# K's load on a second queue, K's projection ahead of x's transpose, and two more filler matmuls

## The chip, the cores and the metric

The kernel runs on all 8 cores of one Trainium2 chip, in one launch. Each core handles one half (128 query rows) of one of the four batches; there is no traffic between cores. The time is the device time of the slowest core, in microseconds, median over runs. A profile records one execution; times in it count from the span's start.

## The reference

One cross-attention layer and one FFN with experts, on x of 4 x 256 x 128, in float32:

```
x = x + attn(layernorm(x), ctx, ctx, mask)        # 16 heads of 8, w_q, w_k, w_v, w_o, b_o
x = x + ffn(layernorm(x))
attn: scores = Q K^T / sqrt(8); where mask == 0: -1e9; softmax; times V; times w_o^T, plus b_o
ffn:  gate over 32 experts (sigmoid, best 2 of 4 groups, best 8 experts, weights normalised, x 2.5)
      sum of the chosen silu(x Wg^T) * (x Wu^T) Wd^T, 64 hidden each, plus one shared expert of 128
```

## The kernel before

Every core loads with SP's queue, in this order: x (64 KB), the K pack (258 KB: the context transposed, w_k, w_q and four columns that mark rows of a head), the mask, the V pack (w_v, w_o and the gate's weights), the bias rows, and then the FFN's three weight arrays of 1088 KB each. SP holds those three back until the K pack is in (line 222).

TensorE's order is written out by hand. First it runs seven filler matmuls on constants (`keep_awake(WARM, m_ps)`, line 345), whose result nobody reads. Then come the transpose of the centred x (line 349, `xcT`), K's projection (line 351, waits for the K pack), a transpose that spreads 1/deviation over the columns (line 353, `rstdT`), and x's projection to queries (line 355). ScalarE copies each of the three results out of PSUM, in the order xcT, rstdT, kT (lines 475 to 479). VectorE then places the queries in four steps (`q_placed`, line 539), each of which needs the query projection and rstdT; the first batch of scores (line 290) needs q_placed and kT. After the first four units of scores come the masks (line 280) and V's projection (line 366). From there on the kernel works through 8 units of two heads each: row maximum (VectorE), exponential (ScalarE), transpose (TensorE), copies, product with V; then output projection, second layernorm, gate, and the FFN in six groups.

GpSimd computes the deviation's power (line 245) and side sums. VectorE computes the statistics of x (lines 531 to 534) and the mask's bias (line 536) ahead of placing.

The two projections and all transposes here are float32. The fillers write to a PSUM bank that the kernel uses only much later.

Of the kernel before, what the change touches and what calls it, by code (L numbers as in the profile page):

```python
# [18 lines left out]
ACT = mybir.ActivationFunctionType  # L19
# [29 lines left out]
ROUTED_SCALING = 2.5  # L49
FILL = -3.0e38  # L50
TAKEN = 3.0e38
WARM = 7
BIAS_LATER = (1, 2, 3)


# [9 lines left out]
def build(nc, x, kpack, vpack, rows, mask, wgT, wuT, wdT, out):  # L65
    with ExitStack() as ctx:
        def sb(name, shape, dt=F32):
            return ctx.enter_context(nc.sbuf_tensor(name, shape, dt))
# [4 lines left out]
        def sem(name):  # L73
            return ctx.enter_context(nc.semaphore(name))
# [3 lines left out]
        k_in = sb("k_in", [P, KPACK])  # L78
# [6 lines left out]
        ctxT = k_in[:, CTX0:CTX0 + S]  # L85
        place_rows = k_in[:, PLACE0:PLACE0 + GH]
        wk, wq = k_in[:, WK0:WK0 + P], k_in[:, WQ0:WQ0 + P]
# [15 lines left out]
        kT = sb("kT", [P, S])  # L103
# [31 lines left out]
        m_ps = s_ps[:, S_RING - 1, :]  # L135

        d_x, d_k = sem("loaded_x"), sem("loaded_k")
# [10 lines left out]
        k_ps, kT_ready = sem("k_ps"), sem("kT_ready")  # L148
# [27 lines left out]
        k_place, v_place = t_ps[:, 0, 0:S], t_ps[:, 1, 2 * P:(2 + KC) * P]  # L176
# [10 lines left out]
        def g_place(k):  # L187
            return t_ps[:, k % GATE_RING, 0:FFN_GROUPS[k][1] * P]

        def u_place(k):  # L190
            if k == 0:
                return o_ps[:, 2 * P:3 * P]
            first, count = FFN_GROUPS[k]
            return s_ps[:, first // 4, first % 4 * P:(first % 4 + count) * P]

        def t_bank(u):
            return s_ps[:, u, :] if u in OWN_BANK else t_ps[:, u % (T_RING + 3), :]
# [5 lines left out]
        def s_place(u, i):  # L203

            return s_bank(u)[:, i * S:(i + 1) * S]
# [9 lines left out]
        @block.sync  # L215
        def _(sp):
            sp.dma_start(x_sb[:, :], x).then_inc(d_x, 16)  # L217
            sp.dma_start(k_in[:, :], kpack).then_inc(d_k, 16)
            sp.dma_start(mask_sb[:, :], mask).then_inc(d_mask, 16)
            sp.dma_start(v_in[:, :], vpack).then_inc(d_v, 16)  # L220
            sp.dma_start(row_sb[:, :], rows.partition_broadcast(P)).then_inc(d_rows, 16)
            sp.wait_ge(d_k, 16)
            sp.dma_start(wu_sb[:, :], wuT).then_inc(d_wu, 16)
            sp.dma_start(wg_sb[:, :], wgT).then_inc(d_wg, 16)
            sp.dma_start(wd_sb[:, :, :], wdT).then_inc(d_wd, 16)
            sp.wait_ge(y_ready, 1)
            sp.dma_start(out, y_sb[:, :]).then_inc(stored, 16)
            sp.wait_ge(stored, 16)
# [49 lines left out]
        def _(pe):  # L278
# [61 lines left out]
            def keep_awake(count, bank):  # L340

                for _ in range(count):
                    nc.tensor.matmul(bank[0:ROWS, :], ones[:, 0:ROWS], ones, start=True, stop=True, skip_group_check=True)  # L343

            keep_awake(WARM, m_ps)

            pe.wait_ge(ident_set, 2)
            pe.wait_ge(xc_ready, 1)
            nc.tensor.transpose(xcT_place, xc[:, :], ident).then_inc(xcT_ps, 1)
            pe.wait_ge(d_k, 16)  # L350
            nc.tensor.matmul(k_place, wk, ctxT, start=True, stop=True).then_inc(k_ps, 1)  # L351
            pe.wait_ge(rstd_ready, 1)
            nc.tensor.transpose(rstdT_place, rstd[:, :].broadcast_to([P, P]), ident).then_inc(rstdT_ps, 1)
            pe.wait_ge(xcT_ready, 1)
# [10 lines left out]
            for c in range(KC):  # L365
                last = nc.tensor.matmul(v_place[:, c * P:(c + 1) * P], ctxT[:, c * P:(c + 1) * P], wv,
                                        start=True, stop=True)
# [101 lines left out]
        @block.scalar  # L469
        def _(act):  # L470

            nc.scalar.activation(tiny[:, :], ones[:, 0:1], ACT.Exp)

            act.wait_ge(xcT_ps, 1)
            nc.scalar.activation(xcT[:, :], xcT_place, ACT.Copy).then_inc(xcT_ready, 1)
            act.wait_ge(rstdT_ps, 1)
            nc.scalar.activation(rstdT[:, :], rstdT_place, ACT.Copy).then_inc(rstdT_ready, 1)
            act.wait_ge(k_ps, 1)
            nc.scalar.activation(kT[:, :], k_place, ACT.Copy).then_inc(kT_ready, 1)  # L479

            def exponentials(u):
                act.wait_ge(top_ready, u + 1)
                for i in range(UH):
                    h = UH * u + i
                    slot, r = divmod(h, GH)
                    nc.scalar.activation(prob[:, u, i, :], s_place(u, i),  # L486
                                         ACT.Exp, bias=minus_top[:, h:h + 1],
                                         accum_out=z[:, r, slot:slot + 1]).then_inc(p_ready, 1)

            def turned_copy(u):  # L490
                act.wait_ge(turned, u + 1)
                nc.scalar.activation(probT[:, u, :, :].rearrange("k c q -> k (c q)"), t_bank(u),
                                     ACT.Copy).then_inc(pT_act, 1)

            for u in range(UNITS):
                exponentials(u)
            turned_copy(4)
            turned_copy(6)
            act.wait_ge(zT_ps, 1)
            nc.scalar.activation(zT[:, :], zT_place, ACT.Copy).then_inc(zT_ready, 1)  # L500

            act.wait_ge(x1cT_ps, 1)
            nc.scalar.activation(x1cT[:, :], x1cT_place, ACT.Copy).then_inc(x1cT_ready, 1)

            act.wait_ge(stats2_ready, 1)
            nc.scalar.activation(x1[:, :], m_ps[:, 0:D], ACT.Copy).then_inc(x1_ready, 1)

            act.wait_ge(logit_ready, 1)
            act.wait_ge(minus_rstd2_ready, 1)
            nc.scalar.activation(eneg[:, :], logit_place, ACT.Exp, scale=minus_rstd2[:, :]).then_inc(eneg_ready, 1)  # L510
            nc.scalar.activation(tiny[:, :], ones[:, 0:1], ACT.Silu)

            act.wait_ge(u_ready, UP_ORDER.index(POOL_GROUP) + 1)
            nc.scalar.activation(up_sb[:, :], u_place(POOL_GROUP), ACT.Copy).then_inc(up_copied, 1)
            for k, (_, count) in enumerate(FFN_GROUPS):
                act.wait_ge(g_ready, k + 1)
                nc.scalar.activation(gate[:, k, 0:count * P], g_place(k), ACT.Silu).then_inc(gate_ready, 1)  # L517
# [207 lines left out]
```

## Time and profile before

| what | us |
|---|---|
| median of 3 runs (38.63 to 39.56) | 38.83 |
| profiled execution, whole | 38.87 |
| its span, slowest core (core 5) | 37.1 |
| spans of the eight cores | 34.5 to 37.1 |
| busy on core 5: TensorE, VectorE, ScalarE, GpSimd | 31.9, 21.7, 16.5, 8.3 |
| K pack, issue to landing on core 5 | 4.4 |

The span goes from the first to the last instruction of a core; the whole time has some 1.8 us more around it. The busy shares cover stages of quite different kinds, so what matters for a change in the head is what each instruction there waits for, and in which core.

### The profile page before, as it was taken

How to read it: one execution, taken by the hardware profiler on the slowest of the kernel's cores; microseconds unless marked ns; L12 is line 12 of the kernel's file. 1: busy time of each engine (PE TensorE's matmuls, PEld its weight loads, DVE VectorE, ACT ScalarE, POOL GpSimd, SP SyncE). 2: the span in 40 equal slices, each digit the busy share in tenths (PEclk: the TensorE clock that was granted, in tenths of full speed). 3: DMA queues.
4: the chain of work that ended last, by engine and by line, in shares of the span. 5: the costliest groups of instructions: out<-in, count | busy, mean ns of one | idle time of the engine just before them, and what ended most of it. 6: DMA issues, size and time to landing. Idle time of an engine off the chain costs nothing.

```text
span 37.1 us, 748 instructions; the slowest of 8 cores (34.5 to 37.1 us)
## 1 busy us (share of the span) xinstructions
PE 31.9 (86%) x268; PEld 24.4 (66%) x268; DVE 21.7 (58%) x67; ACT 16.5 (44%) x52; POOL 8.3 (22%) x26
## 2 busy tenths in 40 slices
PE   1999709979999999999999969999999979999500
PEld 1331107638385677696959749999999959999300
DVE  0005203084199999999990352488885788895300
ACT  1940020320039999999990040895406584000000
POOL 3980500887790000000000006000000029100000
PEclk9999999999999999999999999999999999999999
DMA  0069482095999999999510000000000000000010
GB/s 0 8 123 162 102 258 91 9 141 178 328 328 309 375 281 347 281 356 384 244 55 0 0 0 0 0 0 9 18 0 0 0 0 0 0 0 0 0 49 22
DMA packets 1299, 4.14 MB, mean 111 GB/s; under 512 B 144, under 2 KB 784, under 8 KB 912
## 3 DMA queue, kind: packets, MB, share of 16 engines
q1 hardware_dynamic: 1296, 4.10, 37.8%
q8 instruction: 2, 0.03, 0.3%
q14 instruction: 1, 0.01, 0.1%
HBM read 4.03 MB, written 0.07 MB: 110 GB/s over the span
## 4 chain that ended last, share of the span: by engine, by line
PE 51%; DVE 24%; DMA 12%; issue 3%; ACT 2%; SPq 1%; DVEq 0%
DVE minus_top L544 12%; DMA k_in<-in_kpack 12%; PE o_ps L445 10%; PE s_ps L427 10%; PE t_ps L419 10%; DVE probT L550 8%; PE s_ps L290 5%; PE o_ps L332 4%; PE t_ps L351 3%; ACT gate L517 2%; PE t_ps L355 1%; PE s_ps L395 1%; PE t_ps L410 1%; DVE v_wide L564 1%; SPq L217 1%
## 5 line engine op out<-in xcount | busy, mean ns | idle before, releaser
L486 ACT ACTIVATE prob<-s_ps,minus_top 128x256 f32<-128x256 f32 x14 | 6.5, 507 | 3.1 <-DVE minus_top L544 3.1
L544 DVE TENSOR_REDUCE minus_top<-s_ps 128x2 f32<-128x512 f32 x7 | 4.5, 683 | 1.3 <-PE s_ps L290 1.3
L419 PE MATMUL t_ps<-x2T,wg_sb 128*128 128x128 f32 x34 | 4.5, 278 | 0.2 <-ACT gate L517 0.2
L419 PEld LDWEIGHTS t_ps<-x2T,wg_sb 128*128 128x128 f32 x34 | 4.1, 192 | 0.4 <-ACT gate L517 0.4
L290 PE MATMUL s_ps<-kT,q_placed 32*128 32x256 f32 x28 | 4.2, 534 | 0.2 <-DVE q_placed L539 0.2
L445 PE MATMUL o_ps<-wd_sb,hid 128*128 128x128 f32 x34 | 4.0, 275 | 0.0
L427 PE MATMUL s_ps<-x1cT,wu_sb 128*128 128x128 f32 x32 | 3.9, 278 | 0.0
L517 ACT ACTIVATE gate<-t_ps 128x512 f32<-128x512 f32 (+2 forms) x6 | 2.7, 472 | 2.6 <-PE t_ps L419 2.6
L445 PEld LDWEIGHTS o_ps<-wd_sb,hid 128*128 128x128 f32 x34 | 3.9, 192 | 0.0
L343 PE MATMUL s_ps<-const-bfloat16-1.0 128*32 128x512 bf16 x7 | 3.1, 624 | 0.8 <-PEq L717 0.8
L290 PEld LDWEIGHTS s_ps<-kT,q_placed 32*128 32x128 f32 x28 | 2.6, 261 | 1.8 <-ACT kT L479 0.9
L427 PEld LDWEIGHTS s_ps<-x1cT,wu_sb 128*128 128x128 f32 x32 | 3.7, 192 | 0.0
L486 ACT ACTIVATION_READ_ACCUMULATOR prob<-s_ps,minus_top 128x1 f32 x14 | 3.4, 240 | 0.0
L271 POOL TENSOR_TENSOR rstd<-vareps,minus_half 128x1 f32<-128x1 f32 x1 | 0.6, 572 | 11.3 <-DVE vareps L605 11.3
L616 DVE TENSOR_TENSOR hid<-gw_sb,s_ps 128x512 f32<-128x512 f32 (+1 forms) x5 | 2.8, 580 | 0.4 <-POOL gw_sb L275 0.3
L275 POOL TENSOR_TENSOR gw_sb<-gate,up_sb 128x512 f32<-128x512 f32 x1 | 1.3, 1277 | 7.4 <-ACT gate L517 7.4
L280 PE MATMUL s_ps<-bias,identb 128*128 128x512 bf16 x7 | 2.6, 417 | 0.0
L624 DVE TENSOR_TENSOR gw_sb<-s_ps,gate 128x512 f32<-128x512 f32 (+1 forms) x4 | 2.2, 554 | 0.6 <-ACT gate L517 0.6
L305 PE MATMUL t_ps<-ident,prob 128*128 128x128 f32 x16 | 2.5, 280 | 0.0
L343 PEld LDWEIGHTS s_ps<-const-bfloat16-1.0 128*32 128x32 bf16 x7 | 0.9, 133 | 2.2 <-issue 2.2
L305 PEld LDWEIGHTS t_ps<-ident,prob 128*128 128x128 f32 x16 | 1.8, 142 | 0.6 <-issue 0.5
L332 PE MATMUL o_ps<-probT,v_wide 128*32 128x128 f32 x64 | 2.2, 276 | 0.0
(111 smaller groups left out, 48.6 us busy)
## 6 DMA issues: line engine op xcount, KB each, us to landing
wu_sb<-in_wuT SPq DMA_DIRECT2D x1, 1088.0 KB, 7.1
wg_sb<-in_wgT SPq DMA_DIRECT2D x1, 1088.0 KB, 11.4
wd_sb<-in_wdT SPq DMA_DIRECT2D x1, 1088.0 KB, 13.6
k_in<-in_kpack SPq DMA_DIRECT2D x1, 258.0 KB, 4.4
v_in<-in_vpack SPq DMA_DIRECT2D x1, 144.0 KB, 4.4
mask_sb<-in_mask SPq DMA_DIRECT2D x1, 128.0 KB, 4.3
row_sb<-in_rows SPq DMA_DIRECT2D x1, 80.0 KB, 4.1
x_sb<-in_x SPq DMA_DIRECT2D x1, 64.0 KB, 2.3
```

The lines of the kernel that those rows point to most:

```text
L290: last = nc.tensor.matmul(s_place(BATCH * b + j, i), q_placed[rows_of, UH * b + i, :], kT[rows_of, :], start=(i == 0 and BATCH * b + j in ...
L305: last = nc.tensor.transpose(t_place(u, i)[:, c, :], prob[:, u, i, c * P:(c + 1) * P], ident)
L332: last = nc.tensor.matmul(o_ps[ROWS * r:ROWS * (r + 1), 0:P], v_wide[:, c, slot * P + ROWS * r:slot * P + ROWS * (r + 1)], probT[:, u, c, ...
L343: nc.tensor.matmul(bank[0:ROWS, :], ones[:, 0:ROWS], ones, start=True, stop=True, skip_group_check=True)
L419: last = nc.tensor.matmul(g_place(k)[:, i * P:(i + 1) * P], wg_sb[:, (first + i) * P:(first + i + 1) * P], x2T[:, :], start=True, stop=True)
L427: last = nc.tensor.matmul(u_place(k)[:, i * P:(i + 1) * P], wu_sb[:, (first + i) * P:(first + i + 1) * P], (x1cT if k else x2T)[:, :], sta ...
L445: last = nc.tensor.matmul(o_ps[:, 0:D], hid[:, k, i * P:(i + 1) * P], wd_sb[:, first + i, :], start=(k == 0), stop=(k == NFG - 1 and i == ...
L486: nc.scalar.activation(prob[:, u, i, :], s_place(u, i), ACT.Exp, bias=minus_top[:, h:h + 1], accum_out=z[:, r, slot:slot + 1]).then_inc(p_ ...
L517: nc.scalar.activation(gate[:, k, 0:count * P], g_place(k), ACT.Silu).then_inc(gate_ready, 1)
L544: nc.vector.tensor_reduce(minus_top[:, UH * u:UH * (u + 1)], s_bank(u).rearrange("q (i k) -> q i k", k=S), AX.X, ALU.max, negate=True).the ...
L550: nc.vector.tensor_copy(probT[:, u, :, :].rearrange("k c q -> k (c q)"), t_bank(u)).then_inc(pT_dve, 1)
L616: nc.vector.tensor_tensor(hid[:, k, 0:count * P].rearrange("f (i t) -> f i t", t=P), gw_sb[:, k, 0:count * P].rearrange("f (i t) -> f i t" ...
```

## The change

The K pack is issued from ScalarE's queue, as its first instruction. SP no longer waits for it and issues all its other loads in a row. On TensorE one filler is added ahead (eight instead of seven). K's projection moves ahead of x's transpose, and one more filler stands behind x's transpose. On ScalarE the copy of kT moves ahead of that of rstdT. The amount of data, the tiles, and everything behind stay as they are.

```diff
-WARM = 7
+WARM = 8
...
             sp.dma_start(x_sb[:, :], x).then_inc(d_x, 16)
-            sp.dma_start(k_in[:, :], kpack).then_inc(d_k, 16)
             sp.dma_start(mask_sb[:, :], mask).then_inc(d_mask, 16)
             sp.dma_start(v_in[:, :], vpack).then_inc(d_v, 16)
             sp.dma_start(row_sb[:, :], rows.partition_broadcast(P)).then_inc(d_rows, 16)
-            sp.wait_ge(d_k, 16)
             sp.dma_start(wu_sb[:, :], wuT).then_inc(d_wu, 16)
...
             keep_awake(WARM, m_ps)
 
+            pe.wait_ge(d_k, 16)
+            nc.tensor.matmul(k_place, wk, ctxT, start=True, stop=True).then_inc(k_ps, 1)
             pe.wait_ge(ident_set, 2)
             pe.wait_ge(xc_ready, 1)
             nc.tensor.transpose(xcT_place, xc[:, :], ident).then_inc(xcT_ps, 1)
-            pe.wait_ge(d_k, 16)
-            nc.tensor.matmul(k_place, wk, ctxT, start=True, stop=True).then_inc(k_ps, 1)
+            keep_awake(1, m_ps)
             pe.wait_ge(rstd_ready, 1)
             nc.tensor.transpose(rstdT_place, rstd[:, :].broadcast_to([P, P]), ident).then_inc(rstdT_ps, 1)
...
         def _(act):
 
+            act.dma_start(k_in[:, :], kpack).then_inc(d_k, 16)
             nc.scalar.activation(tiny[:, :], ones[:, 0:1], ACT.Exp)
 
             act.wait_ge(xcT_ps, 1)
             nc.scalar.activation(xcT[:, :], xcT_place, ACT.Copy).then_inc(xcT_ready, 1)
+            act.wait_ge(k_ps, 1)
+            nc.scalar.activation(kT[:, :], k_place, ACT.Copy).then_inc(kT_ready, 1)
             act.wait_ge(rstdT_ps, 1)
             nc.scalar.activation(rstdT[:, :], rstdT_place, ACT.Copy).then_inc(rstdT_ready, 1)
-            act.wait_ge(k_ps, 1)
-            nc.scalar.activation(kT[:, :], k_place, ACT.Copy).then_inc(kT_ready, 1)
```

## Rows read from the trace of the kernel before

**Rows 1.** Spans and mean granted clock of the cores.
```profile
core 0: 34.8 us, clock 1.000
...
core 2: 36.7 us, clock 0.954
core 3: 36.1 us, clock 0.996
...
core 5: 37.1 us, clock 0.999
```

**Rows 2.** Chain of waits of core 5: start, length, what.
```profile
1.21 4.37 DMA k_in<-in_kpack
...
7.06 0.44 PE t_ps L355 x2
...
22.64 0.97 PE s_ps L427 x8
```

**Rows 3.** Timeline of core 5, SP's issues: start, length, instruction.
```profile
0.79 0.37 SPq L217 DMA_DIRECT2D x_sb<-in_x  x1
1.21 0.42 SPq L218 DMA_DIRECT2D k_in<-in_kpack  x1
...
2.15 0.43 SPq L220 DMA_DIRECT2D v_in<-in_vpack  x1
...
5.60 0.33 SPq L223 DMA_DIRECT2D wu_sb<-in_wuT  x1
```

**Rows 4.** DMA issues of core 5: size, us from issue to landing.
```profile
wu_sb<-in_wuT SPq DMA_DIRECT2D x1, 1088.0 KB, 7.1
...
k_in<-in_kpack SPq DMA_DIRECT2D x1, 258.0 KB, 4.4
v_in<-in_vpack SPq DMA_DIRECT2D x1, 144.0 KB, 4.4
```

**Rows 5.** Timeline of core 5, the head: start, length, instruction, idle before.
```profile
0.83 3.15 PE L343 MATMUL s_ps<-const-bfloat16-1.0 128*32 128x512 bf16 x7 [0.83 <-PEq L717]
...
4.08 0.45 PE L349 MATMUL t_ps<-ident,xc 128*128 128x128 f32 x1
...
5.62 1.22 PE L351 MATMUL t_ps<-k_in 128*128 128x256 f32 x2 [1.10 <-DMA k_in<-in_kpack]
...
6.64 0.42 PE L353 MATMUL o_ps<-ident,rstd 128*128 128x128 f32 x1
...
7.10 0.28 ACT L477 ACTIVATE rstdT<-o_ps 128x128 f32<-128x128 f32 x1 [2.26 <-PE o_ps L353]
7.27 0.38 ACT L479 ACTIVATE kT<-t_ps 128x256 f32<-128x256 f32 x1
...
7.61 1.12 DVE L539 SCALAR_TENSOR_TENSOR q_placed<-t_ps,k_in,rstdT 128x128 f32<-128x128 f32 x4 [1.31 <-PE t_ps L355]
...
10.64 0.61 PE L366 MATMUL t_ps<-v_in,k_in 128*128 128x128 f32 x4
```

**Rows 6.** Timeline of core 0, the head.
```profile
4.92 0.70 PE L351 MATMUL t_ps<-k_in 128*128 128x256 f32 x2 [0.54 <-DMA k_in<-in_kpack]
...
5.46 0.27 PE L353 MATMUL o_ps<-ident,rstd 128*128 128x128 f32 x1
...
6.08 1.13 DVE L539 SCALAR_TENSOR_TENSOR q_placed<-t_ps,k_in,rstdT 128x128 f32<-128x128 f32 x4 [0.26 <-ACT rstdT L477]
...
8.31 0.61 PE L366 MATMUL t_ps<-v_in,k_in 128*128 128x128 f32 x4
```

**Rows 7.** Timeline of core 3, K's projection.
```profile
4.77 1.22 PE L351 MATMUL t_ps<-k_in 128*128 128x256 f32 x2 [0.39 <-DMA k_in<-in_kpack]
```

**Rows 8.** Core 2 in a stretch: busy per engine, granted clock, DMA share, GB/s.
```profile
7.10:10.40 3.30, 3.30 (x21) 2.01 (x18) 2.03 (x5) 0.89 (x4) 2.04 (x8) 0.50 0.89 206
```

**Rows 9.** Timeline of core 7, K's projection.
```profile
4.07 0.60 PE L351 MATMUL t_ps<-k_in 128*128 128x256 f32 x2
```

**Rows 10.** Core 5 in a stretch: busy per engine, clock, DMA share, GB/s.
```profile
3.00:3.50 0.50, 0.50 (x3) 0.06 (x1) 0.37 (x2) 0.00 (x0) 0.00 (x0) 1.00 1.18 206
```

## The prediction

> **What bounds the kernel now.** I read the spans of all cores first, because the time is that of the slowest one. They run from 34.8 to 37.1 us within one launch [rows 1]: a spread of over 2 us with the same instructions. To find where it arises I compared the start of V's projection (line 366) core by core. Core 0 starts it at 8.31 and ends at 34.8; core 5 starts at 10.64 and ends at 37.1 [rows 1, 5, 6]. From there on both need 26.5 us, and the other six do too, within 0.2. So everything after V's projection is the same length everywhere, and the cores differ in the head alone, which is where the change works.
>
> The chain of waits of core 5 says what the head hangs on: K's pack, issued at 1.21, holds it for 4.37 us, and then comes TensorE's and VectorE's serial work [rows 2]. The first use of FFN weights stands in the same chain at 22.64; the first of these loads, issued at 5.60, needs 7.1 us and is in at 12.7 [rows 2 to 4]. Its hold costs nothing today, and lifting it earns nothing by itself.
>
> The second cause is TensorE's clock. K's projection (line 351) takes 1.22 us in core 5 and 0.70 in core 0 [rows 5, 6], the same matmuls at the two levels, 1.2 and 2.4 GHz. Core 5 had stood idle for 1.10 us in front of it. But the gap alone does not sort the cores: core 3 had only 0.39 us of idleness and still took 1.22 [rows 7]. Core 2 had the high level at K's projection and lost it afterwards: between 7.1 and 10.4 us its granted clock was 0.50, and its span is 36.7 [rows 1, 8]. Four of the eight projected K at the low level (cores 3 and 5 stand in the rows), and core 2 got there later. (In a core's head the column of the granted clock shows 1.00 until the trace's first record of a change; there the level is read from the durations.) That is what the slowest of eight pays for: from K's start to V's start core 5 needs 5.02 us, core 0 3.39 [rows 5, 6].
>
> **K's landing.** The issue moves from SP's second place (1.21) to ScalarE's first, beside x's at 0.79 [rows 3]: 0.42 us earlier. If the transfer is no faster, K's projection starts at 5.62 - 0.42 = 5.20. Bounds: core 7 had K early enough to start at 4.07 directly behind x's transpose [rows 9], so with 0.42 off the low end is about 3.65. At the late end K lands with the v pack, 2.15 + 4.4 = 6.55 [rows 3, 4], which beside the 5.58 of K today is almost 1 us worse. I take 5.20, since bandwidth was not to spare: the sixteen DMA engines are already full at 3.0 to 3.5 us [rows 10], so a second queue saves the issue and little of the transfer. ScalarE pays its issue of 0.4 us ahead of its table load, and its first copy comes only behind K's projection: hidden.
>
> **The longer path behind K.** Before, x had been transposed and copied while K was still in flight. Now K's projection goes first, and x's transpose, its copy, a filler, the transpose of rstd and three copies on ScalarE come behind it. At the low clock, counted from K's start (5.62), line 353's transpose ended at 7.06, which is +1.44; in the new order x's transpose has this place. ScalarE then copies xcT (0.28), kT (0.38), rstdT (0.28), with steps of about 0.04 between them [rows 5]: 1.44 + 0.04 + 0.28 + 0.03 + 0.38 + 0.03 + 0.28 = 2.48, and query placing follows 0.1 later, at +2.6. Before it started at 7.61, +1.99 [rows 5]. The price is 0.6 us. Beside it TensorE does the filler (0.43 at the low clock, from seven in 3.15 us [rows 5]), rstd's transpose and x's projection (0.44 in the chain [rows 2]); xcT is in SBUF at +1.76, so the projection also ends near +2.5, and neither cover is to spare. At the high clock (core 0): line 353 ends at 5.46 + 0.27, which is +0.81; the same copies give +1.85 and placing at +1.95, against 6.08 - 4.92 = +1.16 before [rows 6]. The price is 0.8 us. kT's copy is earlier than before but was never last: placing ends later.
>
> **Fillers.** The eighth filler adds 0.43 us to a row that ended at 0.83 + 3.15 = 3.98 [rows 5], so to 4.41: still ahead of K at 5.20, cost nothing in this core. Where K comes at 4.0, it would cost up to 0.4, in a core that is over 1 us early. The gap ahead of K shrinks from 1.10 to about 0.8 us. Core 3's 0.39 us [rows 7] says that this need not be enough for the high level; I credit nothing.
>
> **The rest.** Mask, v and rows move one place up SP's queue, 0.47 us earlier each; bias was not last in the slow cores. The three big loads now start at about 2.62 (the fifth place: 0.47 us a step from 1.21 and 2.15 [rows 3]) instead of 5.60. They queue behind v on SP's ring but not behind K. I cost them at zero, with the late bound above as what it costs if that cover is gone.
>
> **Sum.** A core like 5: 5.20 + 2.60 + (10.64 - 7.61 = 3.03 from placing to V) = 10.83, plus 26.5: span 37.3, which is 0.2 over the profiled 37.1. The profiled execution took 38.87 in all, 0.04 over the median of 38.83; so 39.0. A core like 2, high at K and lower later: -0.42 + 0.8 on 36.7 gives 37.1, 38.9 in all. Both kinds give about the same, so it matters little which one is last.
>
> **Rivals.** *A, the clock is kept.* If the shorter gap and the filler behind x's transpose leave every core at the high level through the scores, the slowest has 5.20 + 1.95 + (8.31 - 6.08 = 2.23) = 9.38 for V, 1.26 less: 37.6. For it: half of the cores started so already. Against it: cores 3 and 2, and the new wait for xcT is one more pause; one of eight cores is enough to spoil it. Chance 0.16. The Trainium skill's page "TensorE: Matmul & The Clock Gate", section "HAM oscillation — how this bites in real kernels", tells of the same mechanism: waits on a DMA ahead of each burst put the array back to its low clock. [...]
>
> *B, K comes early.* Alone on its queue it lands near core 7's time in all cores, with the projection at 4.4, behind the fillers, without a gap: 4.4 + 1.95 + 2.23 = 8.6, to which core 5's low clock may add up to 0.8: 36.8 to 37.6. Against it: full DMA engines at 3.0 us [rows 10]. Chance 0.09.
>
> *C, slower.* K now shares each DMA engine with mask, v, rows and the weights, which the order of one queue kept behind it. Its place is the wait for K at line 351. If K's projection starts at 6.0 instead of 5.20, V comes at 6.0 + 2.6 + 3.03 = 11.63, 0.99 more than now, 39.8 in all. It decides (over 39.6) from a start of 5.8 on, hardly later than today's 5.62. For it: full engines, 1 MB loads 3 us earlier. Against: SP's own queue still sends mask, v and rows first. Chance 0.20. The Trainium skill, "DMA: Bandwidth & Descriptors", section "Queues, rings and completion order", says that a DMA engine takes its rings in turn, and that the count on the semaphore lands only after all earlier writes of that engine, of other queues too. No trace of one queue shows it; by it C would be likelier than I make it.
>
> *D, a change without effect on the clock or the landing* (K lands with x's share ahead of it, at 5.4 to 5.6): 39.2 to 39.4, inside the forecast's own case.
>
> **Numbers.** The forecast's case, landing 0 to 0.5 earlier and the slowest core at the low clock for a good part of the head, has 0.55 and gives 38.2 to 39.5; the likeliest value is 39.0. A and B make faster 0.25, C makes slower 0.20. About 2% (below 38.05, above 39.61) is what a measurement of this kernel can tell from no change. The range runs from 37.7, at A's value, to 39.9, just past C's, and leaves out some of B and the worst of C, 0.2 together.
>
> **What would show it.** K's projection at about 5.2 in the slowest core; placing 2.6 us behind it at low clock or 1.95 at high, 0.6 to 0.8 longer than now; V's projection to the end still 26.5 in each core; and still at least one core with line 351 at 1.22 us or a granted 0.50 during the scores. Wrong would be: all cores at 0.70 for line 351 and near 35 to 36 in span (A), K at 4.4 or earlier (B), K behind 5.8 (C), or another length than 26.5 behind V, which would mean that the earlier weights touch the rest.

## The result, and the profile after

The changed kernel takes 37.44 us (median of 4 runs, 37.33 to 37.57) against 38.73 for the kernel before beside it (38.61 to 39.56). The ratio is 0.969, with a 95% interval of 0.964 to 0.974: 3.1% faster, where 0.5% slower was forecast and the range began at 37.7.

The spans of all cores, first of all:

```profile
core 0: 35.2 us, clock 0.996
core 1: 35.3 us, clock 1.000
...
core 4: 35.0 us, clock 1.000
core 5: 35.4 us, clock 1.000
core 6: 35.6 us, clock 1.000
core 7: 34.7 us, clock 1.000
```

They now lie within 0.9 us, where they lay 2.6 apart. The fastest cores gained nothing: the fastest before had 34.5, now it is 34.7. Core 0 even got slower (34.8 before [rows 1]). What went away are the slow cores. It is not luck of the profiled run: in the four timed runs the slowest core had 35.6, 35.6, 35.8 and 35.9.

The slowest core's head, from the timeline (start, length, instruction, and in brackets the idle time before it):

```profile
0.79 0.40 ACTq L471 DMA_DIRECT2D k_in<-in_kpack  x1
...
0.83 3.57 PE L341 MATMUL s_ps<-const-bfloat16-1.0 128*32 128x512 bf16 x8 [0.83 <-PEq L717]
...
4.38 1.22 PE L346 MATMUL t_ps<-k_in 128*128 128x256 f32 x2
...
4.72 0.28 DVE L533 TENSOR_SCALAR xc<-x_sb,mean_var 128x128 f32<-128x128 f32 x1
...
5.39 0.42 PE L349 MATMUL t_ps<-ident,xc 128*128 128x128 f32 x1
...
5.74 0.58 PE L341 MATMUL s_ps<-const-bfloat16-1.0 128*32 128x512 bf16 x1
...
6.61 0.28 ACT L479 ACTIVATE rstdT<-o_ps 128x128 f32<-128x128 f32 x1 [0.21 <-PE o_ps L352]
...
6.92 1.13 DVE L539 SCALAR_TENSOR_TENSOR q_placed<-t_ps,k_in,rstdT 128x128 f32<-128x128 f32 x4 [1.66 <-ACT rstdT L479]
...
7.42 1.15 PE L288 MATMUL s_ps<-kT,q_placed 32*128 32x256 f32 x16 [0.41 <-DVE q_placed L539]
...
9.16 0.61 PE L365 MATMUL t_ps<-v_in,k_in 128*128 128x128 f32 x4
```

And the typical core, core 0:

```profile
4.33 0.70 PE L346 MATMUL t_ps<-k_in 128*128 128x256 f32 x2
...
6.44 1.13 DVE L539 SCALAR_TENSOR_TENSOR q_placed<-t_ps,k_in,rstdT 128x128 f32<-128x128 f32 x4 [1.24 <-ACT rstdT L479]
...
8.68 0.61 PE L365 MATMUL t_ps<-v_in,k_in 128*128 128x128 f32 x4
```

In five of the cores, core 6 among them, K's projection follows the fillers with no wait in front of it; cores 1, 5 and 7 still wait for K, by 0.21, 0.18 and 0.16 us. Core 6 is the only one of the eight in which the projection still takes 1.22 us, the low level of TensorE's clock. Its scores (line 288) already take 1.15 us, the high one, and so do those of the other seven cores. Core 5 of the kernel before projected K in 1.22 us too, and stayed low through most of its scores:

```profile
8.11 1.95 PE L290 MATMUL s_ps<-kT,q_placed 32*128 32x256 f32 x16 [0.19 <-DVE q_placed L539]
```

V's projection starts at 9.16 in the slowest core, against 10.64 [rows 5], and the rest is 35.6 - 9.16 = 26.4 us, as ever. So the slowest core gains 1.48 us, all of it ahead of V's projection. Placing stands 2.1 us (core 0) and 2.5 us (core 6) behind K's projection, later than before [rows 5, 6], as forecast; that loss is paid out of a larger gain.

The loads of core 6, size and us from issue to landing:

```profile
k_in<-in_kpack ACTq DMA_DIRECT2D x1, 258.0 KB, 3.5
...
x_sb<-in_x SPq DMA_DIRECT2D x1, 64.0 KB, 3.4
```

K is in at 0.79 + 3.5 = 4.3 us. In the eight cores it takes 3.3 to 3.7 us now; before it took 2.6 to 4.4, from an issue 0.42 later. x pays for it: 2.6 to 3.4 us, before 1.7 to 2.3. The centred x is ready at 5.0 here, where in core 5 before it was at 3.9; the new order hides this behind K's projection.

### The profile page after: what moved, and what is told of

Read it like the earlier page. It is cut to its first block, busy times and chain, and to the rows that moved or that the text cites. A ratio compares the mean times of both kernels' runs of the same rounds, so it can differ in the third digit from the quotient of the medians.

```text
span 35.6 us, 752 instructions; the slowest of 8 cores (34.7 to 35.6 us)
## 1 busy us (share of the span) xinstructions
PE 31.4 (88%) x270; PEld 23.7 (66%) x270; DVE 21.6 (61%) x67; ACT 16.5 (46%) x52; POOL 8.4 (23%) x26
## 2 busy tenths in 40 slices
DMA packets 1299, 4.14 MB, mean 116 GB/s; under 512 B 144, under 2 KB 784, under 8 KB 912
## 4 chain that ended last, share of the span: by engine, by line
PE 61%; DVE 25%; ACT 3%; issue 2%
DVE minus_top L544 13%; PE s_ps L341 11%; PE o_ps L444 11%; PE s_ps L426 10%; PE t_ps L418 10%; DVE probT L550 8%; PE o_ps L330 4%; PE t_ps L346 3%; PE s_ps L288 3%; ACT gate L517 2%; PE s_ps L394 1%; PE t_ps L409 1%; DVE v_wide L564 1%; DVE q_placed L539 1%; PE s_ps L399 1%
## 5 line engine op out<-in xcount | busy, mean ns | idle before, releaser
L341 PE MATMUL s_ps<-const-bfloat16-1.0 128*32 128x512 bf16 x9 | 4.2, 620 | 0.8 <-PEq L717 0.8
L288 PE MATMUL s_ps<-kT,q_placed 32*128 32x256 f32 x28 | 3.4, 399 | 0.4 <-DVE q_placed L539 0.4
L288 PEld LDWEIGHTS s_ps<-kT,q_placed 32*128 32x128 f32 x28 | 2.1, 184 | 1.6 <-issue 1.5
```

Source lines behind the costliest of these rows:

```text
L288: last = nc.tensor.matmul(s_place(BATCH * b + j, i), q_placed[rows_of, UH * b + i, :], kT[rows_of, :], start=(i == 0 and BATCH * b + j in ...
```

## The experiments

**Theory.** The slow cores lose their time to TensorE's clock, and they lose the clock in TensorE's waits in the head, the one for K above all; the change cuts these waits from both ends (K earlier, fillers longer, no pause for x ahead of K). **Rivals:** the early K is worth the time by itself; the second queue is what makes K early; the lifted hold does it; the new order does it without fillers. The first four runs shared one chip and one set of runs of the kernel before, and so did each later four. In these groups the kernel before gave 39.6 to 39.9 in the median, with single runs from 38.4 to 41.0, so kernels of a group are compared with each other and by the spans of their cores. The fastest single run of the kernel before in the four groups was 38.96, 38.43, 38.79 and 38.80; the change and the versions below that equal it stayed at 37.9 or under in all but three runs (39.03, 39.12 and 39.13).

### Which part of the loads

K on ScalarE's queue alone:

```diff
-            sp.dma_start(k_in[:, :], kpack).then_inc(d_k, 16)
+            act.dma_start(k_in[:, :], kpack).then_inc(d_k, 16)      # first on ScalarE
```

> The kernel before with one edit: the K pack goes out on ScalarE's queue; SP's hold before the FFN weights, TensorE's order and the seven fillers stay. Theory Q (a queue of its own lets K's packets run without the gap that they have behind x's): K's packets end by about 4.0 us in every core, K's projection starts by 4.6, time 37.4 to 37.9. Rival H (the hold or what it orders made K late): K's packets still end at up to 4.9 to 5.3 us and the time is 38.3 to 38.9.

Measured: 39.28 us (38.55 to 39.79) beside 39.63; ratio 0.983, interval 0.966 to 1.000. K landed 3.5 to 4.2 us after its issue at 0.79, so by 5.0. But its projection started at 4.63 to 5.42, behind x's transpose, which now came at 4.4 to 5.2: theory Q has the landing nearly right and the time wrong. K was no longer what TensorE waited for; x was.

The hold alone:

```diff
-            sp.wait_ge(d_k, 16)
```

> The kernel before with SP's hold before the FFN weights taken out, nothing else. Theory Q: K lands as before (packets end at 3.5 to 5.3 us), the weights come earlier, which nobody needs: 38.5 to 39.0. Rival H: K's landing comes nearer by 0.5 us or more and the time falls under 38.2. A third way, contention: the weights' packets slow K down, over 39.2.

Measured: 39.84 us (39.05 to 39.99) beside 39.63. That is over the 39.2 named for contention, but so is the kernel before, and K's landing did not move: 2.9 to 4.5 us after its issue, against 2.6 to 4.4. K's projection started at 4.14 to 5.80. The hold had nothing to do with K's landing, nor did the earlier weights cost anything that could be seen in it. Core 5 shows that an early K does not save a core by itself. It projected K at 4.14 with no wait and in 0.70 us, but then stood idle for the mask's bias, and its scores ran at the low level for most of their time:

```profile
6.97 0.39 PE L279 MATMUL s_ps<-bias,identb 128*128 128x512 bf16 x1 [1.80 <-DVE bias L535]
...
7.32 2.04 PE L289 MATMUL s_ps<-kT,q_placed 32*128 32x256 f32 x16
```

K first on SP's queue, x second:

```diff
+            sp.dma_start(k_in[:, :], kpack).then_inc(d_k, 16)
             sp.dma_start(x_sb[:, :], x).then_inc(d_x, 16)
-            sp.dma_start(k_in[:, :], kpack).then_inc(d_k, 16)
```

> The kernel before with K's pack first on SP's queue and x second; hold, order and fillers as before. Rival P (what counts is that K is issued first, at 0.79 us, not that it has a queue of its own): K's packets end by 4.0 us in every core, the time is 37.4 to 38.0, or a little over it because x then comes late. Theory Q: K's packets end 0.4 us earlier than before, at 3.1 to 4.9 us, the gap stays in them, and x lands behind it: 38.3 to 39.3.

Measured: 39.34 us (38.81 to 39.68) beside 39.63; ratio 0.987, interval 0.974 to 1.000. The loads of core 4 and its head:

```profile
k_in<-in_kpack SPq DMA_DIRECT2D x1, 258.0 KB, 3.0
...
x_sb<-in_x SPq DMA_DIRECT2D x1, 64.0 KB, 3.3
```

```profile
5.11 0.29 DVE L533 TENSOR_SCALAR xc<-x_sb,mean_var 128x128 f32<-128x128 f32 x1
...
5.54 0.44 PE L349 MATMUL t_ps<-ident,xc 128*128 128x128 f32 x1 [1.57 <-DVE xc L533]
...
5.78 1.06 PE L351 MATMUL t_ps<-k_in 128*128 128x256 f32 x2
```

K was in 2.6 to 3.3 us after its issue in all eight cores, by 4.1: an early landing needs no queue of its own, only the first place. This is rival P's landing without rival P's time: x, transposed first, is late, TensorE idles 1.57 us for it, and K's projection is as late as before and at the low level (1.06 us, where the cores of that run at the high level took 0.60).

The change's loads together, order and fillers of before:

> The change's loads alone: K on ScalarE's queue and no hold; TensorE's and ScalarE's order and the seven fillers of the kernel before. If the early K is what makes the time (theory Q), 37.2 to 37.8. If the order and the fillers are what keeps TensorE at its high clock (theory C), one or more cores do K's projection at the low level (1.22 us) and the time is 38.0 to 38.8.

Measured: 39.44 us (38.75 to 40.26) beside 39.63. Core 0 of it:

```profile
4.93 0.45 PE L347 MATMUL t_ps<-ident,xc 128*128 128x128 f32 x1 [0.96 <-DVE xc L532]
...
5.17 1.06 PE L349 MATMUL t_ps<-k_in 128*128 128x256 f32 x2
...
10.77 1.01 PE L364 MATMUL t_ps<-v_in,k_in 128*128 128x128 f32 x4
```

The idle time ahead of the first transpose is now x's (0.96 us), and the core ends at 37.7. Half of the diff, without the other half, gives no gain that four runs can tell from the kernel before's scatter: theory C has the sign, though even its time (38.0 to 38.8) was too good.

### Order and fillers

The other half alone, with the old loads:

> The change's other half alone: TensorE's and ScalarE's new order and the two fillers, with the loads of the kernel before (K second on SP's queue, hold kept). K starts its projection at 4.3 to 5.7 us as before, and placing comes 1.95 (high clock) to 2.6 us (low) behind it. This is the case that my forecast described: 0 to 2% slower than before. If the order and the fillers alone keep the clock (theory C without the early K), it is over 2% faster.

Measured: 41.09 us (40.85 to 41.18), beside 39.87: the slowest kernel of all, and by more than my forecast's case gave. Core 3, 39.1 us:

```profile
5.26 1.22 PE L348 MATMUL t_ps<-k_in 128*128 128x256 f32 x2 [0.86 <-DMA k_in<-in_kpack]
...
8.19 1.12 DVE L540 SCALAR_TENSOR_TENSOR q_placed<-t_ps,k_in,rstdT 128x128 f32<-128x128 f32 x4 [2.25 <-PE t_ps L356]
...
8.69 2.09 PE L290 MATMUL s_ps<-kT,q_placed 32*128 32x256 f32 x16 [0.19 <-DVE q_placed L540]
...
11.96 1.06 PE L367 MATMUL t_ps<-v_in,k_in 128*128 128x128 f32 x4
```

With K late, nothing at all can run ahead of it, x's transpose included. The core waits 0.86 us, works at the low level, and needs 2.93 us from K to placing where I had put 2.6; the scores take 2.09 us and V comes at 11.96. Five of the eight cores waited just as visibly for K (0.43 to 1.24 us) and still had the high level at its projection (0.70 us): a wait is a risk to a core's clock, not a sure loss. But one of eight cores sets the time. The new order is good only with an early K.

K first on SP's queue under the new order and fillers:

> The changed kernel with K's pack first on SP's queue and x second, instead of K on ScalarE's: order, fillers and the missing hold as changed. If what matters is that K is in behind the fillers (by 4.3 us) and the rest can wait for x, it is as fast as the change within 1%. If the second queue is needed, K's projection starts later than 4.6 us in some core or the later x (centred at 4.3 to 5.4 us) leaves a gap that costs the clock: 1% to 3% slower than the change.

Measured: 37.48 us (37.37 to 37.62), like the change itself, while the kernel before had 39.87. ScalarE's queue can be left out of the change; K ahead of x cannot (the kernel above also has the hold back, which by itself moved nothing). K's projection started at 4.33, behind the fillers, in all eight cores. Core 7:

```profile
4.33 1.22 PE L347 MATMUL t_ps<-k_in 128*128 128x256 f32 x2
...
7.64 1.15 PE L289 MATMUL s_ps<-kT,q_placed 32*128 32x256 f32 x16 [0.41 <-DVE q_placed L539]
```

Seven of the eight cores projected K at the low level here, and yet the time is that of the change, since the scores took 1.15 us in all eight. What counts is that the high level is there by the scores, not at K's projection.

The changed kernel without the two added fillers:

```diff
-WARM = 8
+WARM = 7
...
-            keep_awake(1, m_ps)
```

> The changed kernel without its two added fillers (seven ahead, none behind x's transpose). Theory C (the clock is kept by TensorE having no gap): the fillers end at about 4.0 us, K comes at 4.2 to 4.6, and the wait for xcT is empty, so in some cores of most runs the clock is low in the head or is lost in the scores; 37.8 to 38.8. Rival O (the early K and the order do it, the fillers nothing): 37.2 to 37.6.

Measured: 39.94 us (39.49 to 40.17) beside 39.87: all of the gain is gone (2.4 us against the kernels of the same group with both fillers), more than theory C asked for, and rival O falls. Five cores kept spans of 35.1 to 35.4, three had 36.7 to 37.8. Core 0:

```profile
4.55 1.22 PE L346 MATMUL t_ps<-k_in 128*128 128x256 f32 x2 [0.58 <-DMA k_in<-in_kpack]
...
7.76 2.09 PE L288 MATMUL s_ps<-kT,q_placed 32*128 32x256 f32 x16 [0.19 <-DVE q_placed L538]
...
11.04 0.85 PE L364 MATMUL t_ps<-v_in,k_in 128*128 128x128 f32 x4
```

K was at hand at 4.5 us, and still V's projection came at 11.04, because this core, with 0.58 us of waiting in front and the pauses behind, stayed at the low level through its scores. Core 6 did so with no wait for K at all:

```profile
3.99 1.22 PE L346 MATMUL t_ps<-k_in 128*128 128x256 f32 x2
...
7.21 2.09 PE L288 MATMUL s_ps<-kT,q_placed 32*128 32x256 f32 x16 [0.19 <-DVE q_placed L538]
```

So the early K by itself is worth nothing in the time, and the wait for K is not the only one that counts.

Each filler alone. The one behind x's transpose taken out:

> The changed kernel without the filler behind x's transpose; eight ahead as changed. Without both fillers the time was 39.9 us. If the eighth one ahead is what counts (it closes the stretch from 4.0 us to K's landing), this stays at 37.3 to 37.7. If the pause for xcT's copy costs the clock too, some core ends past 36.5 and the time is 38.3 or more.

Measured: 39.95 us (37.51 to 40.2). In the profiled run the mean granted clock was 0.865 to 0.873 on every core, so that run says nothing; only one of the four had no core above 35.8. It was measured again.

> The changed kernel without the filler behind x's transpose, measured again, because the granted clock of the first profile was 0.87 in all cores through the whole kernel. Theory: the pause for xcT's copy can cost a core its clock, though less often than the stretch ahead of K: some of the runs have a core past 36.5, median 37.5 to 40.0. Rival: the eighth filler alone does it, all runs at 37.3 to 37.7.

Measured: 38.87 us (38.85 to 40.54), beside 37.64 for the change in the same group. Every run had two or more cores at 37.0 or above. Core 4:

```profile
4.67 1.22 PE L346 MATMUL t_ps<-k_in 128*128 128x256 f32 x2 [0.27 <-DMA k_in<-in_kpack]
...
7.39 1.13 DVE L538 SCALAR_TENSOR_TENSOR q_placed<-t_ps,k_in,rstdT 128x128 f32<-128x128 f32 x4 [1.56 <-PE t_ps L353]
...
7.89 2.09 PE L288 MATMUL s_ps<-kT,q_placed 32*128 32x256 f32 x16 [0.19 <-DVE q_placed L538]
```

The eighth filler alone is not enough; this one is worth 1.2 us; three of the four runs lie at 38.85 to 38.88. And with seven ahead but the other in place:

> The changed kernel with seven fillers ahead instead of eight; the one behind x's transpose stays. If the eighth one counts, the gap of 0.1 to 0.6 us in front of K comes back and the slowest core ends past 36.5 in most runs: 38.3 to 39.9. If the one behind x's transpose counts, 37.3 to 37.7.

Measured: 40.09 us (39.88 to 40.61) beside 39.87: without the eighth filler the rest of the change gives nothing. The length of the wait for K does not sort its cores: core 4 waited 0.71 us and was at the high level, core 7 waited 0.21 us and took 2.09 us for its scores. Its core 3 waits 0.49 us for K, works at the low level through the scores and ends at 38.3.

ScalarE's copies in the old order:

> The changed kernel with ScalarE's copy of rstdT ahead of kT's, as before the change. In the changed kernel placing starts some 0.03 us behind rstdT's copy, which stands behind kT's; x's projection ends 0.1 us earlier. In most cores rstdT's transpose comes only after kT's copy could have ended, so this moves nothing: within 0.5% of the change.

Measured: 37.55 us (37.38 to 37.60), against 37.44 and 37.64 for the change. As expected, that part of the diff moves nothing.

### Covering the wait, and nothing else

```diff
             nc.tensor.transpose(xcT_place, xc[:, :], ident).then_inc(xcT_ps, 1)
+            keep_awake(3, m_ps)
             pe.wait_ge(d_k, 16)
```

> The kernel before with three fillers between x's transpose and K's projection, nothing else: loads, hold and order as before. If the clock lost in K's wait is what the kernel before paid, and neither the early K nor the new order is needed for themselves, K's projection runs at the high level at 5.0 to 5.6 us in nearly all cores, placing comes 1.2 behind it, V at 8.5 to 9.2: 37.2 to 37.8. If a late K cannot be bridged, the slowest core stays past 36.5 and the time is 38.5 or more.

Measured: 37.86 us (37.74 to 39.13) beside 39.87; ratio 0.954, interval 0.941 to 0.967. Its three runs from 37.74 to 37.87 are 2.4% or more under even the fastest run of the kernel before (38.79). Core 4, where K took 4.2 us from its issue at 1.21 and so was in at 5.4, near the 5.58 of core 5 before:

```profile
4.07 0.45 PE L349 MATMUL t_ps<-ident,xc 128*128 128x128 f32 x1
...
4.44 1.10 PE L343 MATMUL s_ps<-const-bfloat16-1.0 128*32 128x512 bf16 x3
...
5.49 0.70 PE L352 MATMUL t_ps<-k_in 128*128 128x256 f32 x2
...
6.65 1.13 DVE L540 SCALAR_TENSOR_TENSOR q_placed<-t_ps,k_in,rstdT 128x128 f32<-128x128 f32 x4
...
7.14 1.15 PE L290 MATMUL s_ps<-kT,q_placed 32*128 32x256 f32 x16
...
8.88 0.61 PE L367 MATMUL t_ps<-v_in,k_in 128*128 128x128 f32 x4
```

K's projection starts at 5.49, against 5.62 in core 5 before [rows 5], yet takes 0.70 us instead of 1.22, and V's comes at 8.88 instead of 10.64. These rows against those are the whole case: the same order, a start only 0.13 us earlier, hardly any idle time in front of it, and 1.76 us less at V. That core ends at 35.4, and no core of that run after 36.0. The last to end, core 7, did K's projection at 5.70 in 1.11 us, and its scores in 1.15. One of the four runs (39.13) still had a core at 37.4.

With mask, V pack and bias rows on ScalarE's queue beside it:

> As the run before it, and mask, V pack and bias rows go out on ScalarE's queue, so that SP sends x and then K with only the held weights behind. If K's late landing comes from sharing with mask and V, this makes it no better or worse, since they now run beside it from the start: K's projection at 5.0 to 5.9, 37.4 to 38.5. If it comes from one queue's own gaps, K lands by 4.5 in all cores with x as early as before (centred at 3.1 to 3.6), and the time falls to 36.7 to 37.2, under the change.

Measured: 39.79 us (37.88 to 40.89). Core 6, the slowest:

```profile
4.92 0.45 PE L346 MATMUL t_ps<-ident,xc 128*128 128x128 f32 x1 [0.94 <-DVE xc L534]
...
5.30 1.46 PE L340 MATMUL s_ps<-const-bfloat16-1.0 128*32 128x512 bf16 x3
...
6.69 1.22 PE L349 MATMUL t_ps<-k_in 128*128 128x256 f32 x2
```

Both cases of the expectation missed the time. K took 3.3 to 4.9 us and x 2.3 to 3.1, where the kernel before had up to 4.4 and 2.3: loads on the other queue made both later, not earlier. The idle time moved ahead of x's transpose (0.94 us), where nothing covers it, and the three fillers then stood in K's way. So a late landing of K is no gap of its own queue; the case in which it would have been one is out.

Last, on one chip, the change once more, the three fillers once more, and a longer cover (four fillers, one more ahead of the scores):

> The changed kernel once more, on the chip and beside the runs of the three others of this group, as their yardstick: 37.3 to 37.6.

Measured: 37.64 us (37.58 to 39.03), beside 39.85 for the kernel before (38.80 to 40.44). Between the medians the change gains 5.5% here, between the fastest runs 3%: how much it shows depends on how many cores of the kernel before miss the high level in a run. K landed later than in the first profile, 3.2 to 4.1 us after its issue, and core 1 waited for it:

```profile
4.93 0.70 PE L346 MATMUL t_ps<-k_in 128*128 128x256 f32 x2 [0.69 <-DMA k_in<-in_kpack]
...
7.22 1.15 PE L288 MATMUL s_ps<-kT,q_placed 32*128 32x256 f32 x16 [0.40 <-DVE q_placed L539]
```

Five of its eight cores waited for K, 0.16 to 0.69 us, and none lost the high level in its scores. So the change does not close the wait; it leaves little enough of it.

> The kernel before with three fillers between x's transpose and K's projection, again, beside the change itself. If covering K's wait is worth all of the change, the two agree within 0.5%. If the early K has a worth of its own, this is 0.3 to 0.5 us slower (37.7 to 38.0), its slowest core being the one whose K lands last.

Measured: 37.78 us (37.74 to 39.12): 0.14 us from the change, within 0.4%. Its slowest cores start K's projection at 5.70 to 5.71, right behind the third filler, which the low level had made last that long.

> As the run before it with four fillers in K's wait and one more between the first mask matmul and the first scores. If a core whose K lands late still drops or is late to its clock with three, this makes the slowest core faster by up to 0.4 us and the slow outlier (39.1 in one of four runs) goes away; where the four fillers outlast K's landing they cost up to 0.4 us in a core that is early anyway. 37.4 to 37.9.

Measured: 38.07 us (38.05 to 38.19), behind the 37.4 to 37.9 expected. None of its four runs went over 38.2, while both others had one at 39; but the typical time is 0.3 us longer, since in its slowest cores K's projection waits for the fourth filler (6.13 us in two cores) instead of K. Four runs each are too few to say that the outlier is cured. None of these versions beats the change in the median.

One figure holds over all of these profiles. In the seven of the kernels that reached 37.4 to 38.1 (the change twice, K first on SP's queue, ScalarE's old order, three fillers twice, five fillers), the first scores took 1.15 us in every one of the 56 cores. Every other kernel's profile in which the clock was whole has at least one core with 2.09 us.

## Why the prediction was wrong

*The bound, right.* The head decides, the rest is 26.4 to 26.7 us in every core of every profile in which the clock was whole by then, and the slow cores are the ones at the low clock.

*Where the sum went wrong.* It put V's projection of the slowest core at 10.83; core 6 started it at 9.16, so 1.67 us are missing. Of these, K's start is 0.82 (4.38 instead of 5.20), the path from there to placing 0.06 (2.54 instead of 2.60), and the stretch from placing to V 0.79 (2.24 instead of the 3.03 that I had carried over from core 5). The first is the landing, the last is the clock in the scores.

*K's landing, wrong by 0.6 to 1.0 us.* I took a start of 5.20 for K's projection; it was 4.16 to 4.58 (4.33 to 4.93 when the change was measured again). The step that failed is the one from full DMA engines [rows 10] to "saves the issue and little of the transfer". K needed less than before because it no longer stood behind x, and the cost went to x, whose landing grew by about 1 us. I had x's transpose off the path and never asked what a later x would do to the old order; the runs of the loads alone show it: TensorE then waited for x, 0.42 to 1.83 us, and the gain was 0.2 to 0.35 us in the median, within the scatter.

*The longer path, near at the high level and too small at the low one.* Placing came 1.78 to 2.22 us behind the start of K's projection in the seven other cores against 1.95 forecast, and 2.54 in core 6 against 2.6. But where a core stays low throughout, it is 2.93: the filler takes 0.61 and rstd's transpose 0.48 there, so x's projection and not the chain of copies comes last.

*The fillers, wrong, and the step that decided.* "I credit nothing" was the costly sentence. I had seen that the slow cores lost the clock and that K's wait lay ahead of it, and took core 3's gap of 0.39 us [rows 7] as a sign that a smaller gap would not help. The length of that one gap does not say which core loses its clock (0.71 us did no harm where 0.21 us went with low scores), so one core's gap could not tell what less idle time is worth to the slowest of eight. The runs show that the whole gain hangs on it: the kernel with three fillers and nothing else gets the time of the change within 0.4%. Taken out, the one added filler costs 1.2 us (38.87 against 37.64), and without the other nothing is left of the gain (40.09, the kernel before 39.87). Why a given gap costs one core its clock and leaves another alone stays open; the runs show only how often.

*The rivals.* What happened is A's clock with B's landing: K's projection at 4.38, which is B's 4.4, and the high level in the scores of every core, which is A. B's sum, 36.8 to 37.6, holds the measured 37.44. A's 37.6 is close in part by luck, as its start of K was 0.82 us too late and its path to placing 0.59 us too short; and the range began at 37.7, which left even A's own figure out. I gave the two separate chances of 0.16 and 0.09. They belonged together, since an early K is what leaves little idle time behind a given number of fillers. The section "HAM oscillation — how this bites in real kernels" of the page "TensorE: Matmul & The Clock Gate" in the Trainium skill, which I had cited for A, tells of waits on a DMA that put the array back to its low clock. The runs agree so far that covering such a wait of 1.1 us brought K's projection from 1.22 to 0.70 us; but waits of 0.16 to 0.69 us stayed in front of K in the change without harm to the scores. C, the slower side, did not occur: K took 3.3 to 3.7 us beside mask, V pack and the weights (3.2 to 4.1 when measured again), and without the hold 2.9 to 4.5, much as before.

*The weights, right.* Issued at 2.62, the first took 9.3 us and was in at 11.9, nine us before its use at 21.0.

## What to carry to other kernels

When cores with the same instructions differ, compare one instruction's duration between a fast and a slow core before pricing any wait: here the clock lost in a wait of 1.1 us cost more than the wait. A wait that nothing can shorten may be covered by idle matmuls. Here the cover had to reach near the slowest core's landing and into the pauses behind it: with the eighth filler missing the gain was gone (40.09 us), with the other missing about half of it (38.87, where the change has 37.64 and the kernel before 39.85), and a longer cover than needed cost 0.3 us (38.07 against 37.78). The time of eight cores is that of the worst one, so a change can be worth 3% though it makes the fastest core slower.

## What the runs showed of the hardware

- Being first in a queue was worth more than having a queue: K first on SP's queue landed 2.6 to 3.3 us after its issue (two profiles), first on ScalarE's beside x 3.3 to 3.7 in the change's first profile and 3.2 to 4.2 over all profiles with it there, second on SP's queue behind x 2.6 to 4.4 in the kernel before.
- Two loads issued at the same instant on two queues slowed each other down: x first on SP's queue with K behind it took 1.7 to 2.3 us, beside K on the other queue 2.6 to 3.4; K took up to 3.3 us alone in front and up to 4.2 beside x.
- A core that misses the high level at its first real matmul can miss it for long: core 3 of the kernel with the old loads and the new order had TensorE at work from 5.26 us with short pauses, and its scores, from 8.69 us on, still took 2.09 us instead of 1.15. Core 7 of the same run began in the same way (K's projection at 5.28, 1.22 us) and had its scores in 1.18 us.
- A late loss is possible too: core 2 of the kernel before and core 5 of the one without the hold projected K in 0.70 us and then took 1.96 and 2.04 us for their scores.
